# The last seven expert slots at 128 rows instead of 256, with a slot table made for two sizes

**Trace summary.** The page is one execution under the profiler, slowest core; times in us unless marked ns, Lnnn a source line. Parts: engine busy times, 40 slices in busy tenths (PEclk is TensorE's granted clock), DMA queues, the critical chain, the costliest instruction groups (busy, mean ns, idle before and its releaser), DMA issues. The chain is left out here.

```text
span 2411.8 us, 50710 instructions
## 1 busy us (share of the span) xinstructions
PE 2129.9 (88%) x19205; PEld 955.5 (40%) x19206; DVE 1851.5 (77%) x2517; ACT 1500.0 (62%) x2105; POOL 614.6 (25%) x745
## 2 busy tenths in 40 slices
PE   7999789999999999999999999999885699999940
PEld 3555322222222222222222222222343589999940
DVE  8877568888899899989999998998774445454546
ACT  5655446676777777777777877788564233333327
POOL 1000023363533533322200000000154333333321
PEclk9999879999999999999999999999887799999975
DMA  3127322335233224111300000001345411111145
GB/s 99 62 81 158 116 47 98 75 129 132 85 110 87 85 96 100 67 65 53 83 31 25 7 17 30 31 17 59 101 155 192 169 47 53 44 53 45 44 153 79
DMA packets 99807, 191.60 MB, mean 79 GB/s; under 512 B 11777, under 2 KB 67588, under 8 KB 97440
## 3 DMA queue, kind: packets, MB, share of 16 engines
q1 hardware_dynamic: 70944, 91.11, 14.2%
q0 software_dynamic: 28672, 97.84, 12.6%
HBM read 87.15 MB, written 101.44 MB: 78 GB/s over the span
## 5 line engine op out<-in xcount | busy, mean ns | idle before, releaser
L1128 ACT ACTIVATE k_raw<-a_R 128x1024 f32<-128x1024 f32 (+3 forms) x1152 | 1089.4, 953 | 402.2 <-PE a_R L1384 375.2
L1191 DVE TENSOR_REDUCE a_mx<-a_R 128x2 f32<-128x1024 f32 (+1 forms) x1024 | 1188.3, 1204 | 116.6 <-PE a_R L1400 62.2
L1429 PE MATMUL a_O<-k_raw 128*17 128x256 f32 (+4 forms) x8960 | 698.9, 385 | 26.8 <-ACT k_raw L1128 17.7
L1400 PE MATMUL a_R<-k_raw,k_ring 48*128 48x512 f16 (+3 forms) x2304 | 437.7, 377 | 54.6 <-DVE a_mx L1191 12.3
L1384 PE MATMUL a_R<-k_ring,k_raw 49*128 49x512 f16 (+3 forms) x2304 | 439.5, 378 | 23.2 <-DVE a_mx L1191 16.2
L1028 POOL TENSOR_SCALAR_AFFINE_SELECT k_raw<-k_raw 128x256 f32<-128x256 f32 x256 | 103.9, 406 | 1029.7 <-ACT k_raw L1128 1027.8
L1384 PEld LDWEIGHTS a_R<-k_ring,k_raw 49*128 49x128 f16 x2304 | 111.5, 93 | 495.4 <-issue 243.0
L1620 ACT ACTIVATE k_ring<-e_H,k_tri 128x256 f32<-128x256 f32 x312 | 130.6, 470 | 264.5 <-PE e_H L1672 264.5
L1429 PEld LDWEIGHTS a_O<-k_raw 128*17 128x17 f32 x8960 | 152.2, 96 | 292.9 <-issue 229.6
L1672 PE MATMUL e_H<-e_xT,k_raw 128*128 128x256 f16 x1872 | 211.7, 273 | 0.0
L1688 PE MATMUL e_Y<-k_raw,k_ring 128*128 x1872 | 210.6, 273 | 0.0
(11 more groups left out here) (225 smaller groups left out, 1602.8 us busy)
## 6 DMA issues: line engine op xcount, KB each, us to landing
places_d<-k_h POOLq DMA_DIRECT2D x45, 780.0 KB, 6.4
k_h<-in_w POOLq DMA_DIRECT2D x16, 1024.0 KB, 6.5
wt_d<-a_parts POOLq DMA_DIRECT2D x16, 1024.0 KB, 4.4
k_raw<-wt_d SPq DMA_DIRECT2D x16, 1024.0 KB
e_x<-places_d SPq DMA_DIRECT2D x39, 260.0 KB, 2.8
qk_d<-k_ring SPq DMA_DIRECT2D x8, 1024.0 KB, 4.5
k_ring<-qk_d SPq DMA_DIRECT2D x48, 128.0 KB, 5.3
k_raw<-qk_d SPq DMA_DIRECT2D x48, 128.0 KB, 8.7
```

What stands on the lines that cost most here:

```text
L1128: act.activation(Pt[:, n % P_SLOTS, :, c0:], R[:, 2 * slot:2 * slot + 2, c0:], ACT.Exp, scale=HD ** -0.5 / (QK_SCALE * QK_SCALE)).then_inc ...
L1191: dve.tensor_reduce(row.rearrange("p (b a t) -> p b a t", b=2, a=2)[:, :, pr, t], R[:, 2 * slot:2 * slot + 2, 0:width], AX.X, ALU.max).the ...
L1400: mm = pe.matmul(R[:, 2 * slot + b, at:at + width], queries(q)[rows, pair, t * P:(t + 1) * P], Kt[rows, kk, pair, 0:width], start=True, st ...
L1429: mm = pe.matmul(O[h * VW:h * VW + HD + 1, cols], V[:, kk * TPC + j, g * GROUP + h, :], Pt[:, (2 * step + h // 2) % P_SLOTS, h % 2, cols], ...
```

**Starting point.**

| what | before |
| --- | --- |
| time, median of 3 runs | 2413.66 us (2413.65 to 2413.88) |
| time of the profiled execution | 2413.84 us |
| its span | 2411.8 us |
| busy PE / DVE / ACT / POOL, share of the span | 88% / 77% / 62% / 25% |
| up matmuls, L1672 | x1872, busy 211.7 us |
| down matmuls, L1688 | x1872, busy 210.6 us |
| one weight load there, mean | 98 ns |
| TensorE in 1920 to 2310 us | busy throughout, granted clock 1.00 |

**Computes.**

```python
probs = softmax(h @ wg)                       # 4096 x 8
topv, topi = top_k(probs, 2)
topv = topv / topv.sum(-1, keepdims=True)
w = (topv[..., None] * one_hot(topi, 8)).sum(-2)
h1 = gelu(einsum('bsd,edf->ebsf', h, w1) + bb1)   # w1: 8 x 256 x 1024
y = einsum('ebsf,efd->ebsd', h1, w2) + bb2        # w2: 8 x 1024 x 256
moe = einsum('ebsd,bse->bsd', y, w)
return layernorm(h + moe, g2, b2)
```

**Modification.** The table now holds 32 whole slots of 256 rows and seven half slots of 128 rows. Each expert's list is taken as pairs of blocks of 128 rows, with at most one odd block left over. Whole slots take the pairs of all experts first and then odd blocks; half slots take what is left, and every slot gets its expert and first row from that order. The seven half slots run with shapes of 128 rows in the written-out part of the pipeline; the loop covers 12 pairs of steps instead of 15.

```diff
-TILE_SLOTS = 2 * S // PLACES + EXPERTS - 1
+WHOLE_SLOTS = 2 * S // PLACES
+HALF_SLOTS = EXPERTS - 1
+TILE_SLOTS = WHOLE_SLOTS + HALF_SLOTS
+SEGMENTS = 2 * EXPERTS
...
# table(), VectorE: 13 operations become 32
-                did("tiles", dve.tensor_reduce(tot[:, 1], gridc, AX.X, ALU.add))
...
-                did("tiles", dve.tensor_copy(row_of[:, :], tbase))
+                did("tiles", dve.tensor_reduce(runs[:, 0:SEGMENTS].rearrange("p (k e) -> p k e", k=2),
+                                               gridc.rearrange("p e (t k) -> p k e t", k=2), AX.X, ALU.add))
...
+                did("tiles", dve.tensor_tensor(after[:, whole], positions(whole, WHOLE_SLOTS), ends_of(0, WHOLE_SLOTS), ALU.is_ge))
+                did("tiles", dve.tensor_tensor(after[:, halves], positions(halves, HALF_SLOTS), ends_of(1, HALF_SLOTS), ALU.is_ge))
+                did("tiles", dve.tensor_reduce(ef[:, 0], after, AX.X, ALU.add))
...
+                did("tiles", dve.tensor_copy(row_of[:, :], ef[:, 3]))
...
# expert_phase()
+        def blocks(t):
+            return 1 if isinstance(t, int) and t >= WHOLE_SLOTS else RPT
...
-            with fori(1, (TILE_SLOTS - AHEAD) // 2 - 1) as i:
+            loops = (WHOLE_SLOTS - AHEAD - 3) // 2
+            with fori(1, 1 + loops) as i:
...
-            for t in range(2 * ((TILE_SLOTS - AHEAD) // 2) - 1, TILE_SLOTS + 1):
+            for t in range(3 + 2 * loops, TILE_SLOTS + 1):
...
-                sp.dma_start(x[:, b], places_d[ds(row, PLACES), :].rearrange("(q p) d -> p q d", p=P))\
+                n = blocks(t)
+                sp.dma_start(x[:, b, 0:n], places_d[ds(row, n * P), :].rearrange("(q p) d -> p q d", p=P))\
...
-                for q in range(RPT):
+                for q in range(blocks(t)):
                     pool.indirect_dma_start(ys_d, bass.IndirectOffsetOnAxis(slot[:, t % SLOTS, q:q + 1], 0), y[b][:, q],
...
-                    act.activation(g[:, f], Hb[f // FPB][:, f % FPB], ACT.Gelu_apprx_tanh,
+                    act.activation(g[:, f, 0:n], Hb[f // FPB][:, f % FPB, 0:n], ACT.Gelu_apprx_tanh,
...
-                    for q in range(RPT):
+                    for q in range(blocks(t)):
                         mm = pe.transpose(T[b][:, h, q * P:(q + 1) * P], x[:, b, q, h * P:(h + 1) * P], ident[:, :])
...
-                                mm = pe.matmul(Hb[f // FPB][:, f % FPB], wf, xT[:, b, xp, h], start=(n == 0),
+                                mm = pe.matmul(Hb[f // FPB][:, f % FPB, 0:width], wf, xT[:, b, xp, h, 0:width], start=(n == 0),
...
-                for q in range(RPT):
+                for q in range(blocks(t)):
                     n = 0
                     for f in range(FB):
```

More of the change, by code:

```diff
@@ L34 @@
 RPT = PLACES // P
-TILE_SLOTS = 2 * S // PLACES + EXPERTS - 1
-SPARE_TILES = TILE_SLOTS - 2 * S // PLACES
-PLACE_ROWS = EXPERTS * S + SPARE_TILES * PLACES
+WHOLE_SLOTS = 2 * S // PLACES
+HALF_SLOTS = EXPERTS - 1
+TILE_SLOTS = WHOLE_SLOTS + HALF_SLOTS
+PLACE_ROWS = EXPERTS * S + HALF_SLOTS * PLACES
+SEGMENTS = 2 * EXPERTS
 ROW = D + 4
@@ L794, in attention_phase @@
         cut = [0]
-        for n in (EXPERTS * TILES, EXPERTS * TILES, TILE_SLOTS * EXPERTS, TILE_SLOTS * EXPERTS, TILE_SLOTS, 4 * EXPERTS,
-                  2 * TILE_SLOTS, 3 * TILES):
+        for n in (EXPERTS * TILES, EXPERTS * TILES, TILE_SLOTS, TILE_SLOTS * SEGMENTS, EXPERTS, 3 * EXPERTS, 2 * SEGMENTS,
+                  2 * SEGMENTS, EXPERTS, 2 * (SEGMENTS + 1), 2 * SEGMENTS, 1, 4 * TILE_SLOTS, 3 * TILES):
             cut.append(cut[-1] + n)
-        grid, gridc, tl, tlc, tbase, tot, ef, odds = (old[2][:, a:b] for a, b in zip(cut, cut[1:]))
+        grid, gridc, item, after, totals, runs, ends_at, begins, odd_at, first, steps, skipped, ef, odds = (
+            old[2][:, a:b] for a, b in zip(cut, cut[1:]))
         grid, gridc = (x.rearrange("p (e t) -> p e t", e=EXPERTS) for x in (grid, gridc))
-        tl, tlc = (x.rearrange("p (t e) -> p t e", e=EXPERTS) for x in (tl, tlc))
-        tot = tot.rearrange("p (k e) -> p k e", k=4)
-        ef = ef.rearrange("p (k t) -> p k t", k=2)
+        after = after.rearrange("p (t k) -> p t k", k=SEGMENTS)
+        ends_at, begins, first, steps = (x.rearrange("p (v k) -> p v k", v=2) for x in (ends_at, begins, first, steps))
+        ef = ef.rearrange("p (k t) -> p k t", k=4)
         odds = odds.rearrange("p (k t) -> p k t", k=3)
@@ L1110, in _ @@
             pool.wait_ge(s["scores"], at_unit_end(UNITS - 1))
-            for x, pattern in ((grid, [[0, EXPERTS], [PLACES, TILES]]), (tl, [[1, TILE_SLOTS], [0, EXPERTS]])):
+            for x, pattern in ((grid, [[0, EXPERTS], [P, TILES]]), (item, [[1, TILE_SLOTS]])):
                 pool.iota(x, pattern=pattern, base=0, channel_multiplier=0,
@@ L1309, in table @@
                 dve.wait_ge(s["counted"], CHUNKS + 1)
-                did("tiles", dve.tensor_copy(tot[:, 0], N[:, 0:EXPERTS]))
-                did("tiles", dve.tensor_tensor(gridc, grid,
-                                               tot[:, 0].unsqueeze(2).broadcast_to([P, EXPERTS, TILES]), ALU.is_lt))
-                did("tiles", dve.tensor_reduce(tot[:, 1], gridc, AX.X, ALU.add))
-                did("tiles", dve.tensor_tensor_scan(out=tot[:, 2], data0=one[:, 0:EXPERTS], data1=tot[:, 1], initial=0.0,
-                                                    op0=ALU.mult, op1=ALU.add))
@@ L1316, in table @@
[L1316 to L1320, removed]
-                did("tiles", dve.tensor_copy(expert_of[:, :], expert_f[:, :]))
@@ L1322, in table @@
[L1322 to L1325, removed]
-                did("tiles", dve.tensor_copy(row_of[:, :], tbase))
+                pairs, singles = slice(0, EXPERTS), slice(EXPERTS, SEGMENTS)
@@ new lines, in table, with ends_of, positions @@
+                whole, halves = slice(0, WHOLE_SLOTS), slice(WHOLE_SLOTS, TILE_SLOTS)
+                run, double = runs[:, EXPERTS:], runs[:, EXPERTS:SEGMENTS]
+                all_pairs = ends_at[:, 0, EXPERTS - 1:EXPERTS]
+                places_at = segment[:, 0, :]
+                def ends_of(v, slots):
+                    return ends_at[:, v].unsqueeze(1).broadcast_to([P, slots, SEGMENTS])
+                def positions(at, slots):
+                    return item[:, at].unsqueeze(2).broadcast_to([P, slots, SEGMENTS])
@@ new lines, in table @@
+                did("tiles", dve.tensor_copy(totals, N[:, 0:EXPERTS]))
+                did("tiles", dve.tensor_tensor(gridc, grid, totals.unsqueeze(2).broadcast_to([P, EXPERTS, TILES]), ALU.is_lt))
+                did("tiles", dve.tensor_reduce(runs[:, 0:SEGMENTS].rearrange("p (k e) -> p k e", k=2),
+                                               gridc.rearrange("p e (t k) -> p k e t", k=2), AX.X, ALU.add))
+                did("tiles", dve.tensor_tensor(runs[:, SEGMENTS:], runs[:, 0:EXPERTS], double, ALU.subtract))
@@ new lines, in table @@
+                did("tiles", dve.tensor_tensor_scan(out=ends_at[:, 0], data0=one[:, 0:SEGMENTS], data1=run, initial=0.0,
+                                                    op0=ALU.mult, op1=ALU.add))
+                did("tiles", dve.tensor_scalar(ends_at[:, 1, pairs], ends_at[:, 0, pairs], 2.0, None, ALU.mult))
+                did("tiles", dve.tensor_scalar(ends_at[:, 1, singles], ends_at[:, 0, singles], all_pairs, None, ALU.add))
+                did("tiles", dve.tensor_scalar(skipped, all_pairs, float(WHOLE_SLOTS), None, ALU.min))
@@ new lines, in table @@
+                did("tiles", dve.tensor_scalar(item[:, halves], item[:, halves], skipped, None, ALU.add))
+                did("tiles", dve.tensor_tensor(after[:, whole], positions(whole, WHOLE_SLOTS), ends_of(0, WHOLE_SLOTS), ALU.is_ge))
+                did("tiles", dve.tensor_tensor(after[:, halves], positions(halves, HALF_SLOTS), ends_of(1, HALF_SLOTS), ALU.is_ge))
+                did("tiles", dve.tensor_reduce(ef[:, 0], after, AX.X, ALU.add))
+                did("tiles", dve.tensor_scalar(ef[:, 1], ef[:, 0], float(EXPERTS), -float(EXPERTS), ALU.is_ge, ALU.mult))
@@ new lines, in table @@
+                did("tiles", dve.tensor_tensor(ef[:, 1], ef[:, 0], ef[:, 1], ALU.add))
+                did("tiles", dve.tensor_scalar(expert_f[:, :], ef[:, 1], float(EXPERTS - 1), None, ALU.min))
+                did("tiles", dve.tensor_copy(expert_of[:, :], expert_f[:, :]))
+                did("tiles", dve.tensor_tensor(begins[:, 0], ends_at[:, 0], run, ALU.subtract))
+                did("tiles", dve.tensor_tensor(begins[:, 1, singles], ends_at[:, 1, singles], runs[:, SEGMENTS:], ALU.subtract))
@@ new lines, in table @@
+                did("tiles", dve.scalar_tensor_tensor(odd_at, double, float(PLACES), places_at, ALU.mult, ALU.add))
+                for v in range(2):
+                    unit = float((PLACES, P)[v])
+                    did("tiles", dve.scalar_tensor_tensor(first[:, v, pairs], begins[:, 0, pairs], -float(PLACES), places_at,
+                                                          ALU.mult, ALU.add))
```

(58 more changed lines are left out.)

**Forecast.** The prediction took TensorE's matmuls and weight loads in the expert stage as the bound: 2413.7 - 38 (seven half slots) - 1.3 (one store fewer) plus about 1 us of small waits gives 2375 us, 8 in 10 between 2370 and 2385 us.

**Effect.** Run time went down by 0.87%.

With the change the kernel takes 2391.59 us (median of 4 runs, 2389.46 to 2394.69), against 2413.68 us before (median of 4 runs): a ratio of 0.9913, with a 95% interval of 0.9898 to 0.9927. It is faster by 22.1 us, not by the 38.7 us of the forecast, and lies above the forecast range.

What follows compares the result with a forecast made beforehand.

Steps and rivals of the forecast that it cites:

- TensorE stays the bound: Expert stage, half slots: TensorE falls to about 5.5 us a slot, ScalarE and VectorE to about 3 us each.
- 38 us from seven slots: Expert stage: if matmul time goes by columns, seven slots of 128 rows save 7 x 5.4 = 38 us.
- Weight loads keep pace with matmuls of 128 columns, at 0.055 us each: Up product of half slots: loads can start about 0.04 us apart, faster than the 0.055 us needed.
- The rival named in the prediction, loads no closer than 0.1 us: Half slots' up product stays nearly as it was, giving about 2390 us; no chance of its own given.
- ScalarE and VectorE about 3 us a slot, and so not the bound: Expert stage, half slots: their work per slot falls by nearly half, to about 3 us each.
- The slot table 5.5 us longer, and hidden ahead of the first load: Slot table before the expert stage: 5.5 us more, done near 1884 us, before the first load at 1887.68 us.
- One indirect store fewer behind the last slot, 1.3 us: End of the expert stage: one indirect store fewer goes out behind the last slot, saving about 1.3 us.
- The way to a slower time, gaps between the short matmuls that let the granted clock fall to half: Half slots gain nothing and the table's 5.5 us is exposed: 2419 us; chance of slower 0.02.

**Why the prediction was too fast.**

The forecast was 2375 us, the time is 2391.59 us. It rested on a sum: a slot of 128 rows takes half of a whole slot's 10.9 us on TensorE, about 5.5 us, so seven slots save 38 us. The direction and the source of the gain were right: half the rows are half the array work, 5.5 us of matmuls a slot with fixed addresses against 10.9. What failed is the step "TensorE stays the bound" at 5.5 us a slot, which measured 8.26 us. It took TensorE for its array: columns and weight loads were priced, the engine's sequencer, with records for all of a half slot's 8.26 us, stood at nothing.

- **The main cause.** Since a slot's expert is known only at run time, TensorE's sequencer works out the address of each block of expert weights: 32 for an up product and 16 for a down product, in slots of 256 and of 128 rows alike, 0.12 to 0.15 us each, and it reads the expert number twice, about 0.8 us each with the register work and the waits around it. In a half slot's step these records follow one another for the whole 8.26 us. Under a whole slot's 10.9 us of matmuls they were hidden; a half slot's matmuls are only 5.5 us. With the addresses of the half slots fixed (every half slot takes the same expert's weights, with as many matmuls, weight loads and waits as after the change), the step fell to 5.5 us and the kernel to 2372.84 us, 38.6 us under the kernel before beside it. With half of the up addresses the step was 6.0 to 6.3 us, and with half the columns and all addresses the time stayed at 2391.97 us. So the missing 17 us are the sequencer's.
- **38 us from seven slots:** the sum was right for the array and is what the fixed addresses gave. With the addresses in place the stretch of the seven slots shrank by 21.9 us, from 86.6 to 64.7 us.
- **Weight loads keep pace with matmuls of 128 columns, at 0.055 us each:** right. With fixed addresses they start 0.057 us apart, and TensorE is busy without a gap. The rival named in the prediction, loads no closer than 0.1 us, gave 2390 us, which is almost the time measured, but for a cause that did not occur: a time that fits is no proof of the mechanism.
- **ScalarE and VectorE about 3 us a slot, and so not the bound:** right. With fixed addresses a slot takes ScalarE 3.0 us (eight activations 2.63, a cast 0.37) and VectorE 3.1 us, and TensorE is busy throughout. "Nearly half" was too much for the fall: on the timeline of before a slot takes them 3.9 and 5.2 us.
- **The slot table 5.5 us longer, and hidden ahead of the first load:** right. It became 5.3 us longer (9.85 against 4.55 us), and the first up product started 0.2 us later.
- **One indirect store fewer behind the last slot, 1.3 us:** right in size. From the last slot's bias step to the final stage's first load it is 4.0 us (2298.75 to 2302.72), before 5.5 us (2319.34 to 2324.85).
- **The way to a slower time, gaps between the short matmuls that let the granted clock fall to half:** the gaps came, the fall did not. The granted clock was 1.00 through the half slots; 0.50 is what the trace of before has where TensorE has no matmul, from 2330 to 2412 us.

The profile of before held the missing term. Asked for the up product's line, its trace lists 32 records of the sequencer within 4.3 us, beside 5.2 us of weight loads; with the 16 of the down product and two reads of the expert number the sequencer's records of one step run for 8.6 us (from 1930.64 to 1939.21) of its 10.9, a margin of a fifth, for a change that halves the larger side. In the groups of the profile's page these records do not stand, since register work is not counted as busy.

Side by side, the two traces show the sequencer ahead of the matmuls and then level with them. In the whole slot of before, the records of the up product's addresses start from 1931.59 to 1935.91 us and its matmuls from 1932.58 to 1937.71; in the half slot of after, the addresses from 2271.21 to 2275.39 us and the matmuls from 2271.33 to 2275.50.

**What to carry to other kernels.**

Before halving the work per instruction, count what an engine's sequencer does per instruction, register and address work above all. Here it did not shrink with the tile: 8.6 us of records were hidden under a whole slot's 10.9 us and paced a half slot whose matmuls need 5.5 us. Ask the trace of before for all records of the line, not for busy shares alone, and take the longer of the two sums as the price of the small tile. Where a tile's addresses hang on a value read at run time, count the distinct addresses: here each cost 0.12 to 0.15 us, and two matmuls that shared one were paced no slower than one alone, with 0.124 us to the next address in both cases.

**What the runs showed of the hardware.**

- A matmul over 256 columns is recorded with 0.273 us, and the next starts 0.109 us later; over 128 columns, with fixed addresses, it is 0.219 and 0.056 us.
- An address worked out in registers on TensorE's sequencer has a record of mostly 0.046 us, but in the up product the next mostly starts 0.124 us later, with one weight load between them or with two; with 16 fewer of them a step was 2.0 us shorter.
- Reading one number from on-chip memory into a register of TensorE took 0.30 us by its record (0.297 us in the step shown), and 0.75 to 0.87 us with the register work and the waits around it.
- A weight load of 128x128 is recorded with 0.10 us, and 48 of them with matmuls of 128 columns between them still went through in 2.78 us, once their addresses were fixed.
- In the kernel with 64 columns the granted clock fell from 1.00 to 0.50 three times in the half slots; ahead of the first fall the up matmuls, of 64 columns each, stood 0.09 us apart; in the kernel after, with 128 columns at that spacing, it stayed at 1.00.
